# Attention over 32 batches on one core: probabilities of two units weighed together, strip by strip

## The chip, the core and the metric

The kernel runs on one core of one Trainium2 chip. The metric is the device time of one execution in microseconds, a median of several. In what follows PE is TensorE's matmul, PEld its weight load, DVE VectorE, ACT ScalarE, POOL GpSimd and SP SyncE.

## What is computed

A gated block over x of 32 batches x 128 rows x 1024 columns, with a context of the same shape. Cut to what matters here:

```python
def proj(x, W, bias):                       # q, k and v: 16 heads x 4 superpositions of width 16
    y = (x @ W.T + bias).reshape(b, s, H, dk, M)
    return jnp.transpose(y, (0, 2, 1, 3, 4))
qh, kh, vh = (interfere(proj(...)) for q, k, v)
scores  = jnp.einsum('bhqdm,bhkdm->bhqkm', qh, kh) / math.sqrt(dk)
weights = jax.nn.softmax(scores, axis=3)
out = jnp.einsum('bhqkm,bhkdm->bhqdm', weights, vh)      # "weighing"
x = x + tanh(g_xattn) * (out @ Wo.T + bo)
x = x + tanh(g_ffn) * router_block(layernorm(x))         # 64 experts, the best 8
```

So each batch has 64 small attentions (16 heads x 4 superpositions, called heads from here on), each of 128 queries, 128 keys and a width of 16.

## The kernel before, in words

Three stages write q, k and v to memory; the fourth, `attention_output_stage`, does all the rest and is the one that the change touches. A batch's 64 heads are cut into 16 **units** of 4 heads. The stage is written out as **steps**, one per unit, on every engine: in step u an engine does its part of unit u, or of an earlier unit by a fixed lag, and beside it some part of the batch before (output projection, layernorm, router). A pass of the loop holds two batches, that is 32 steps; the first six batches and the last two are written out ahead of and behind the loop. The steps of a batch are numbered 0 to 15 here.

The way of one unit, in order:

- PE `score` (L814), in step u: two matmuls into one of two banks `pS`. It waits until ACT has done the exponentials of the unit two before.
- DVE `maximum` (L1034), in step u, then ACT `exponentials` (L924), four of them, in step u.
- DVE `invert` (L1039) one step later, and POOL `normalise` (L996).
- PE `transpose` (L822), in step u + 5: four transposes into one of two banks `pP`.
- the **copy** of `pP` into `probT`, in step u + 5: DVE (L1044), but for units 5, 10 and 15 of a batch ACT (L931). There are two buffers `probT`; a copy waits until the unit two before has been weighed (`summed`).
- PE `weigh` (L835), in step u + 6: four heads against the masked values `vm`, each giving 32 columns, added up in pairs in one strip of 32 partitions of `pO`. The profile counts two matmul instructions for each head, eight for each unit.

In a step PE does score, transpose, in 12 of the 16 steps four matmuls of the output projection (`project`, L848, "y" below), and then weigh. Behind weigh come, in odd steps alone, the transposes of the normalised rows (L861, steps 11 and 13), the router (L869, step 15), two small transposes (L875 in step 1, L879 in step 5) and the mix of the experts (L887, steps 7 and 9). Steps 0, 7, 8 and 15 have no y.

DVE does in a step: maximum, invert, copy, and then what the batch before asks for: the low part of the attention rows and the residual (L1050, L1057, steps 7 and 15), statistics (L1064, steps 0 and 7), logits (L1091 to L1093, step 2), the choice of the best experts (L1099 to L1112, step 4), a scaling (L1119, step 5), the last sum (L1126, steps 8 and 10) and the norm (L1068, L1071, L1077, steps 8 and 10). ACT does in a step: its copy, if it has one, then copies for the batch before, the exponentials, and the high part of the attention rows (L937, steps 6 and 14).

The line that decides when a buffer of `probT` may be written, on DVE and on ACT alike:

```python
wait(dve, summed, U - 1)
nc.vector.tensor_copy(probT[u % 2][:, :, :], pP[u % 2][:, :, :]).then_inc(copied, 1)
```

Of the kernel before, what the change touches and what calls it, by code (L numbers as in the profile page):

```python
# [17 lines left out]
ACT = mybir.ActivationFunctionType  # L18
AX = mybir.AxisListType

P = 128
# [6 lines left out]
PAIRS = HE // 2  # L28
PR = 2 * DK
# [7 lines left out]
def wait(engine, semaphore, value):  # L37

    if not (isinstance(value, int) and value <= 0):
        engine.wait_ge(semaphore, value)  # L40
# [546 lines left out]
def attention_output_stage(nc, k, q_hi, q_lo, k_hi, k_lo, v, x, out):  # L587
# [10 lines left out]
    UH = HE // 2  # L598
# [3 lines left out]
    QR = 3 * PR  # L602
    LOADS = 9
    RING = 8
    T_LAG, PV_LAG = 5, 6
    ACT_COPIES = (5, 10, 15)
    halves = D // BANK
    CH = BANK // P
    TERMS = 3 * KC
    Y_STEPS = 6  # L610
    HU = UB // 2
# [31 lines left out]
    with ExitStack() as ctx:  # L643
        def sb(name, shape, dt=F32):
            return ctx.enter_context(nc.sbuf_tensor(f"at_{name}", shape, dt))

        def ps(name, shape):
            return ctx.enter_context(nc.psum_tensor(f"at_{name}", shape, F32))

        def sem(name):  # L650
            return nc.alloc_semaphore(f"at_{name}")
# [4 lines left out]
        vm = [sb(f"vm{n}", [P, KC * PAIRS, 2, PR]) for n in range(2)]  # L656
        nmax = sb("nmax", [P, RING, UH])
        den = sb("den", [P, RING, UH])
        rden = sb("rden", [P, RING, UH])
        prob = [sb(f"prob{n}", [P, UH, P]) for n in range(RING)]  # L660
        probT = [sb(f"probT{n}", [P, UH, P]) for n in range(2)]
        att = [[sb(f"att{n}_{part}", [P, KC, P], F32R) for part in ("hi", "lo")] for n in range(2)]
        xr = [sb(f"xr{n}", [P, D]) for n in range(2)]
        xn = [sb(f"xn{n}", [P, D]) for n in range(2)]
# [18 lines left out]
        pP = [ps(f"pP{n}", [P, UH, P]) for n in range(2)]  # L683
        pO = [ps(f"pO{n}", [P, CH, P]) for n in range(2)]
# [11 lines left out]
        transposed, summed = sem("transposed"), sem("summed")  # L696
        copied, copied_act = sem("copied"), sem("copied_act")
        att_hi, att_lo = sem("att_hi"), sem("att_lo")
# [10 lines left out]
        def due(i, u, at):  # L709

            if (u - at) % UB:
                return None
            ahead = (u - at) // UB
            b = i * ROUND + ahead
            if isinstance(b, int) and not 0 <= b < B:
                return None
            return b, ahead % 2

        def unit_due(i, u, lag):


            U = i * STEPS + u - lag
            if isinstance(U, int) and not 0 <= U < B * UB:
                return None
            ahead = (u - lag) // UB
            return U, (u - lag) % UB, i * ROUND + ahead, ahead % 2

        def rounds(engine, step):

            n = B // ROUND  # L730
            for i in range(PEELED):
                for u in range(STEPS):
                    step(i, u)
            with engine.Fori(PEELED, n - 1) as i:
                for u in range(STEPS):
                    step(i, u)
            for i in range(n - 1, n):
                for u in range(STEPS):
                    step(i, u)
            for u in range(DEPTH - UB + 1):  # L740
                step(n + u // STEPS, u % STEPS)

        def wait_copied(engine, b, u):

            if u in ACT_COPIES:
                engine.wait_ge(copied_act, b * len(ACT_COPIES) + ACT_COPIES.index(u) + 1)
            else:
                engine.wait_ge(copied, b * (UB - len(ACT_COPIES)) + u + 1 - sum(c < u for c in ACT_COPIES))
# [57 lines left out]
        def _(pe):  # L806
# [11 lines left out]
            def transpose(U, u, b, s):  # L818
                pe.wait_ge(normed, U + 1)
                wait_unit_copied_before(pe, U, u, b, 2)  # L820
                for h in range(UH):
                    last = nc.tensor.transpose(pP[u % 2][:, h, :], prob[u % RING][:, h, :], k.ident[:, :])  # L822
                last.then_inc(transposed, 1)

            def weigh(U, u, b, s):
                c, half = u // 2, u % 2
                wait_copied(pe, b, u)
                if u == 0:
                    pe.wait_ge(v_masked, (b + 1) * MASKS)
                if u % HU == 0:  # L830
                    wait(pe, att_lo, (b - 1) * 2 + u // HU + 1)
                for h in range(UH):
                    e = half * UH + h
                    pair, one = e // 2, e % 2
                    last = nc.tensor.matmul(pO[c // CH][pair * PR:(pair + 1) * PR, c % CH, :],  # L835
                                            vm[s][:, c * PAIRS + pair, one, :], probT[u % 2][:, h, :],
                                            start=(one == 0), stop=(one == 1))
                last.then_inc(summed, 1)

            def project(b, s, h, part):  # L840

# [75 lines left out]
        @block.scalar  # L917
        def _(act):
            def exponentials(U, u, b, s):

                act.wait_ge(maxed, U + 1)
                wait(act, transposed, U - RING + 1)
                for h in range(UH):
                    last = nc.scalar.activation(prob[u % RING][:, h, :], pS[u % 2][:, h, :], ACT.Exp,  # L924
                                                bias=nmax[:, u % RING, h:h + 1], accum_out=den[:, u % RING, h:h + 1])
                last.then_inc(exped, 1)

            def copy(U, u, b, s):
                act.wait_ge(transposed, U + 1)
                wait(act, summed, U - 1)  # L930
                nc.scalar.activation(probT[u % 2][:, :, :], pP[u % 2][:, :, :], ACT.Copy).then_inc(copied_act, 1)  # L931

            def take_att(b, s, h):

                act.wait_ge(summed, b * UB + (h + 1) * HU)
                wait(act, projected, (b - 1) * 2)
                nc.scalar.activation(att[s][0][:, h * CH:(h + 1) * CH, :], pO[h][:, :, :], ACT.Copy).then_inc(att_hi, 1)  # L937

            def copy_n(b, h):
                act.wait_ge(n_turned, b * 2 + h + 1)  # L940
                if h == 0:
                    wait(act, lt_done, b)
                nc.scalar.activation(xnT[:, CH * h:CH * (h + 1), :], pZ[:, :].rearrange("p (c t) -> p c t", t=P),
                                     ACT.Copy).then_inc(n_copied, 1)

            def copy_lt(b):
                act.wait_ge(lt_done, b + 1)
                wait(act, l_turned, b)
                nc.scalar.activation(logitT[:, :], pZ[:, 0:P], ACT.Copy).then_inc(lt_copied, 1)

            def router_exponentials(b):
                act.wait_ge(neg_max, b + 1)
                nc.scalar.activation(expo[:, :], logit[:, 1, :], ACT.Exp, bias=neg_top[:, 0:1],
                                     accum_out=exp_sum[:, 0:1]).then_inc(router_exp, 1)

            def copy_w(b):
                act.wait_ge(w_turned, b + 1)
                wait(act, mixed, 2 * b)
                nc.scalar.activation(wT[:, :], pZ[:, 0:P], ACT.Copy).then_inc(w_copied, 1)

            def step(i, u):
                if (d := unit_due(i, u, T_LAG)) and d[1] in ACT_COPIES:
                    copy(*d)
                for h in range(halves):
                    if d := due(i, u, AT["copy_n"][h]):
                        copy_n(d[0], h)
                if d := due(i, u, AT["copy_lt"]):
                    copy_lt(d[0])
                if d := due(i, u, AT["copy_w"]):
                    copy_w(d[0])  # L970
                if d := unit_due(i, u, 0):
                    exponentials(*d)
                if d := due(i, u, AT["exp"]):
                    router_exponentials(d[0])
                for h in range(halves):
                    if d := due(i, u, AT["att"][h]):
                        take_att(*d, h)

            rounds(act, step)
# [50 lines left out]
        def _(dve):  # L1030
# [9 lines left out]

            def copy(U, u, b, s):
                dve.wait_ge(transposed, U + 1)
                wait(dve, summed, U - 1)
                nc.vector.tensor_copy(probT[u % 2][:, :, :], pP[u % 2][:, :, :]).then_inc(copied, 1)  # L1044

            def take_att(b, s, h):

# [176 lines left out]
```

## Time and profile before

| | us |
|---|---|
| median of 3 runs | 2609.39 (2607.66 to 2609.62) |
| the profiled execution, its span | 2609.7 |
| PE busy | 2426.1 (93%) |
| DVE busy | 1347.1 (52%) |
| ACT busy | 1111.8 (43%) |
| POOL busy | 729.5 (28%) |

The page of the profile cuts the span into 40 slices; the attention stage fills the last 20 or so. There PE is busy nearly all the time and DVE and ACT some seven or eight tenths. The span lies within 0.4 us of the median, so that a change of the span can be read as a change of the median.

### The profile page before, as it was taken

Reading aid. Unit: us, or ns where it says so; the run is one execution under the profiler, and the core shown is the slowest. Engines: PE = TensorE matmul, PEld = TensorE weight load, DVE = VectorE, ACT = ScalarE, POOL = GpSimd, SP = SyncE. Lnnn points to the kernel's source line nnn. Section 1 sums busy time; section 2 is a strip of 40 time slices with the busy share of each in tenths; the row PEclk is TensorE's granted clock in tenths of the full one; section 3 lists DMA queues with packets and bytes.
Section 4 is the critical chain, followed back from the end, with each engine's and each line's share of the span. In section 5 each row is a group of like instructions: output and inputs, shape, how many; then the busy total and the mean of one; then the engine's idle time right before and its main releaser. Section 6 shows DMA issues by size and latency. Waiting matters only on the chain. (4 is left out here: it accounts for less than half of the span.)

```text
span 2609.7 us, 52753 instructions
## 1 busy us (share of the span) xinstructions
PE 2426.1 (93%) x16812; PEld 1961.1 (75%) x16812; DVE 1347.1 (52%) x2933; ACT 1111.8 (43%) x4836; POOL 729.5 (28%) x910
## 2 busy tenths in 40 slices
PE   5999999999997799999499999999999999999997
PEld 4898999989997688888367776666666666666675
DVE  4221121212212534433377877778777777777785
ACT  3110111101111211211287776667676776767772
POOL 0000000000000000000165555555555555555552
PEclk9999999999999899999699999999999999999998
DMA  4222222222223233342564544544445454454431
GB/s 130 97 86 85 104 80 96 88 81 104 83 79 113 97 128 140 120 161 97 152 164 114 121 125 114 120 119 117 114 118 122 114 123 111 121 116 123 116 94 41
DMA packets 188731, 288.79 MB, mean 111 GB/s; under 512 B 28464, under 2 KB 126768, under 8 KB 188528
## 3 DMA queue, kind: packets, MB, share of 16 engines
q1 hardware_dynamic: 188000, 285.34, 37.9%
q14 instruction: 149, 1.22, 0.2%
q10 hardware_dynamic: 528, 1.34, 0.2%
q8 instruction: 54, 0.88, 0.1%
HBM read 185.92 MB, written 100.66 MB: 110 GB/s over the span
## 5 line engine op out<-in xcount | busy, mean ns | idle before, releaser
L924 ACT ACTIVATE at_prob<-at_pS,at_nmax 128x128 f32<-128x128 f32 x2048 | 724.1, 371 | 324.7 <-DVE at_nmax L1034 316.3
L996 POOL TENSOR_TENSOR at_prob<-at_prob,at_rden 128x512 f32<-128x512 f32 x512 | 547.3, 1069 | 561.6 <-DVE at_rden L1039 560.9
L1034 DVE TENSOR_REDUCE at_nmax<-at_pS 128x4 f32<-128x512 f32 x512 | 350.5, 685 | 257.4 <-PE at_pS L814 218.6
L924 ACT ACTIVATION_READ_ACCUMULATOR at_prob<-at_pS,at_nmax 128x1 f32 x2048 | 428.3, 209 | 0.0
L835 PE MATMUL at_pO<-at_probT,at_vm 128*32 128x128 f32 x4096 | 328.8, 280 | 46.8 <-DVE at_probT L1044 46.7
L835 PEld LDWEIGHTS at_pO<-at_probT,at_vm 128*32 128x32 f32 x4096 | 190.3, 109 | 212.3 <-issue 130.6
L248 POOL TENSOR_TENSOR q_rstd<-q_rstd,minus_half 128x1 f32<-128x1 f32 x32 | 17.6, 550 | 1165.1 <-DVE q_rstd L336 1165.1
L281 ACT ACTIVATE kv_st_hi<-kv_pO,kv_bias_t 128x256 fp32r<-128x256 f32 x128 | 60.6, 474 | 631.8 <-PE kv_pO L445 631.8
L822 PE MATMUL at_pP<-ident,at_prob 128*128 128x128 f32 x2048 | 310.8, 274 | 0.0
L814 PE MATMUL at_pS<-at_kbd,at_qp 96*128 96x256 f32 x1024 | 253.5, 330 | 29.1 <-ACT at_prob L924 15.5
L1044 DVE COPY at_probT<-at_pP 128x512 f32<-128x512 f32 x416 | 275.3, 662 | 2.4 <-PE at_pP L822 2.2
L814 PEld LDWEIGHTS at_pS<-at_kbd,at_qp 96*128 96x128 f32 x1024 | 161.2, 193 | 107.0 <-issue 56.5
L822 PEld LDWEIGHTS at_pP<-ident,at_prob 128*128 128x128 f32 x2048 | 239.5, 141 | 0.8 <-issue 0.6
L355 DVE SCALAR_TENSOR_TENSOR kv_st_lo<-kv_pO,kv_bias_t,kv_st_hi 128x256 fp32r<-128x256 f32 x128 | 61.9, 484 | 298.6 <-ACT kv_st_hi L281 298.6
L373 DVE TENSOR_TENSOR kv_st_n<-kv_pO,kv_bias_n 128x512 f32<-128x512 f32 x64 | 44.2, 691 | 299.5 <-PE kv_pO L455 299.5
L281 ACT ACTIVATE q_st_hi<-q_pO,q_bias_t 128x512 fp32r<-128x512 f32 x64 | 44.1, 689 | 305.9 <-PE q_pO L445 305.9
L848 PE MATMUL at_pY<-wo_hi,at_att_hi 128*128 128x512 f32 x512 | 154.5, 425 | 0.9 <-DVE at_xr L1057 0.9
L848 PE MATMUL at_pY<-wo_hi,at_att_lo 128*128 128x512 f32 x512 | 150.3, 415 | 0.0
L848 PE MATMUL at_pY<-wo_lo,at_att_hi 128*128 128x512 f32 x512 | 150.1, 415 | 0.0
L445 PE MATMUL kv_pO<-kv_actT_hi,kv_w_hi 128*128 128x256 f32 x1024 | 146.8, 286 | 1.5 <-DVE kv_actT_lo L348 1.5
L445 PE MATMUL kv_pO<-kv_actT_lo,kv_w_hi 128*128 128x256 f32 x1024 | 144.1, 283 | 0.0
L445 PE MATMUL kv_pO<-kv_actT_hi,kv_w_lo 128*128 128x256 f32 x1024 | 143.7, 283 | 0.0
(126 smaller groups left out, 3730.0 us busy)
## 6 DMA issues: line engine op xcount, KB each, us to landing
at_qp<-q_hi SPq DMA_DIRECT2D x256, 128.0 KB, 2.9
at_kbd<-k_hi SPq DMA_DIRECT2D x512, 64.0 KB, 2.9
kv_x<-in_ctx_dram SPq DMA_DIRECT2D x32, 512.0 KB, 4.8
k_hi<-kv_st_hi SPq DMA_DIRECT2D x32, 512.0 KB, 2.8
k_lo<-kv_st_lo SPq DMA_DIRECT2D x32, 512.0 KB, 3.7
v_rows<-kv_st_n SPq DMA_DIRECT2D x32, 512.0 KB, 2.7
q_x<-in_x_dram SPq DMA_DIRECT2D x32, 512.0 KB, 8.2
q_hi<-q_st_hi SPq DMA_DIRECT2D x16, 1024.0 KB, 4.4
```

What stands on the lines that cost most here:

```text
L281: nc.scalar.activation(st_hi[h][:, :, c % CH, :].bitcast(F32R), pO[c % OB][:, 0:group].rearrange("p (b t) -> p b t", t=P), ACT.Identity, b ...
L355: nc.vector.scalar_tensor_tensor(out=st_lo[h][:, :, c % CH, :].bitcast(F32R), in0=pO[c % OB][:, 0:group].rearrange("p (b t) -> p b t", t=P ...
L373: nc.vector.tensor_tensor(st_n[t][:, h * BANK:(h + 1) * BANK], pO[j % OB][:, :], bias_n[:, h * BANK:(h + 1) * BANK], ALU.add).then_inc(res ...
L445: last = nc.tensor.matmul(pO[c % OB][:, 0:group], w_parts[0][a][:, kc, c * P:(c + 1) * P], actT[s][b][:, kc, :], start=(n == 0 and kc == 0 ...
L814: last = nc.tensor.matmul(pS[u % 2][:, 2 * j:2 * j + 2, :], qp[n][:, q, c, :], kbd[n][:, :, q, c, :], start=True, stop=True)
L822: last = nc.tensor.transpose(pP[u % 2][:, h, :], prob[u % RING][:, h, :], k.ident[:, :])
L835: last = nc.tensor.matmul(pO[c // CH][pair * PR:(pair + 1) * PR, c % CH, :], vm[s][:, c * PAIRS + pair, one, :], probT[u % 2][:, h, :], st ...
L848: last = nc.tensor.matmul(pY[:, :], att[s][a][:, kc, :], k.wo_parts[c][:, kc, h * BANK:(h + 1) * BANK], start=(n == 0), stop=(n == TERMS - 1))
L924: last = nc.scalar.activation(prob[u % RING][:, h, :], pS[u % 2][:, h, :], ACT.Exp, bias=nmax[:, u % RING, h:h + 1], accum_out=den[:, u % ...
L996: nc.gpsimd.tensor_tensor(prob[u % RING][:, :, :], prob[u % RING][:, :, :], rden[:, u % RING, :].unsqueeze(2).to_broadcast([P, UH, P]), AL ...
L1034: nc.vector.tensor_reduce(nmax[:, u % RING, :], pS[u % 2][:, :, :], AX.X, ALU.max, negate=True).then_inc(maxed, 1)
L1044: nc.vector.tensor_copy(probT[u % 2][:, :, :], pP[u % 2][:, :, :]).then_inc(copied, 1)
```

## The change

`weigh` does nothing in the step of an even unit. In the step of an odd unit it waits for the copies of both units of the pair, and weighs all eight heads: first the even head of each of the four strips, then the odd head of each. Only then it raises `summed`, by two. The copies take the number of buffers from a new name, `TURNED`, which is 2, so there are two buffers as before; their wait is for `summed` at U - TURNED + 1, which is U - 1 as before. But since `summed` now rises by two at a time, the copy of an even unit waits until the pair before it has been weighed.

```diff
+    TURNED = 2
...
             def weigh(U, u, b, s):
-                c, half = u // 2, u % 2
+
+                if u % 2 == 0:
+                    return
+                c, first = u // 2, u - 1
+                wait_copied(pe, b, first)
                 wait_copied(pe, b, u)
-                if u == 0:
+                if first == 0:
                     pe.wait_ge(v_masked, (b + 1) * MASKS)
-                if u % HU == 0:
-                    wait(pe, att_lo, (b - 1) * 2 + u // HU + 1)
-                for h in range(UH):
-                    e = half * UH + h
-                    pair, one = e // 2, e % 2
-                    last = nc.tensor.matmul(pO[c // CH][pair * PR:(pair + 1) * PR, c % CH, :],
-                                            vm[s][:, c * PAIRS + pair, one, :], probT[u % 2][:, h, :],
-                                            start=(one == 0), stop=(one == 1))
-                last.then_inc(summed, 1)
+                if first % HU == 0:
+                    wait(pe, att_lo, (b - 1) * 2 + first // HU + 1)
+                for one in range(2):
+                    for pair in range(PAIRS):
+                        e = 2 * pair + one
+                        last = nc.tensor.matmul(pO[c // CH][pair * PR:(pair + 1) * PR, c % CH, :],
+                                                vm[s][:, c * PAIRS + pair, one, :],
+                                                probT[(first + e // UH) % TURNED][:, e % UH, :],
+                                                start=(one == 0), stop=(one == 1))
+                last.then_inc(summed, 2)
...
             def copy(U, u, b, s):
                 act.wait_ge(transposed, U + 1)
-                wait(act, summed, U - 1)
-                nc.scalar.activation(probT[u % 2][:, :, :], pP[u % 2][:, :, :], ACT.Copy).then_inc(copied_act, 1)
+                wait(act, summed, U - TURNED + 1)
+                nc.scalar.activation(probT[u % TURNED][:, :, :], pP[u % 2][:, :, :], ACT.Copy).then_inc(copied_act, 1)
...
             def copy(U, u, b, s):
                 dve.wait_ge(transposed, U + 1)
-                wait(dve, summed, U - 1)
-                nc.vector.tensor_copy(probT[u % 2][:, :, :], pP[u % 2][:, :, :]).then_inc(copied, 1)
+                wait(dve, summed, U - TURNED + 1)
+                nc.vector.tensor_copy(probT[u % TURNED][:, :, :], pP[u % 2][:, :, :]).then_inc(copied, 1)
```

## Rows read from the trace of the kernel before

**Rows 1.** The page: the span, and busy time by engine.

```profile
span 2609.7 us, 52753 instructions
PE 2426.1 (93%) x16812; PEld 1961.1 (75%) x16812; DVE 1347.1 (52%) x2933; ACT 1111.8 (43%) x4836; POOL 729.5 (28%) x910
```

**Rows 2.** Busy time by stretch: window, length, busy by engine (instructions), PEclk, DMA, GB/s.

```profile
1338.00:2590.00 1252.00, 1182.24 (x9392) 863.46 (x9392) 940.38 (x2197) 865.32 (x4270) 675.97 (x828) 0.99 0.46 114
...
1677.00:1681.00 4.00, 4.00 (x23) 2.73 (x20) 3.58 (x9) 2.75 (x16) 2.00 (x2) 0.57 0.46 133
```

**Rows 3.** Waits in 1338 to 2590: who waited for whom, total us, times, longest.

```profile
DVE at_nmax L1034 <- PE at_pS L814: 203.6, 210, 1.6
...
PE at_pO L835 <- DVE at_probT L1044: 46.7, 75, 2.1
DVE at_nmax L1034 <- issue: 37.8, 11, 4.0
```

**Rows 4.** Timeline of PE, one step with y (start us, length us, work).

```profile
1881.81 0.51 PE L814 MATMUL at_pS<-at_kbd,at_qp 96*128 96x256 f32 x2
1882.15 0.60 PE L822 MATMUL at_pP<-ident,at_prob 128*128 128x128 f32 x4
1882.51 1.18 PE L848 MATMUL at_pY<-wo_lo,at_att_hi 128*128 128x512 f32 x4
1883.62 0.64 PE L835 MATMUL at_pO<-at_probT,at_vm 128*32 128x128 f32 x8
1884.18 0.50 PE L814 MATMUL at_pS<-at_kbd,at_qp 96*128 96x256 f32 x2
```

**Rows 5.** The same timeline: the router's sixteen matmuls in step 15, then step 0.

```profile
1874.53 1.09 PE L869 MATMUL at_pZ<-at_xnT,routerT 128*64 128x128 f32 x16
1875.55 0.51 PE L814 MATMUL at_pS<-at_kbd,at_qp 96*128 96x256 f32 x2
```

**Rows 6.** The timeline of steps 7 and 8: weigh, mix, and a score behind the mix.

```profile
1892.96 0.64 PE L835 MATMUL at_pO<-at_probT,at_vm 128*32 128x128 f32 x8 [0.64 <-DVE at_probT L1044]
...
1893.53 0.50 PE L887 MATMUL at_pZ<-e_hi,at_wT 128*128 128x512 f32 x1
...
1893.87 0.39 PE L887 MATMUL at_pZ<-e_lo,at_wT 128*128 128x512 f32 x1
...
1894.10 0.41 PE L814 MATMUL at_pS<-at_kbd,at_qp 96*128 96x256 f32 x2
...
1894.34 0.60 PE L822 MATMUL at_pP<-ident,at_prob 128*128 128x128 f32 x4
```

**Rows 7.** Timeline of DVE in steps 3 to 7 of that batch, cut.

```profile
1883.04 0.66 DVE L1044 COPY at_probT<-at_pP 128x512 f32<-128x512 f32 x1
1884.72 0.69 DVE L1034 TENSOR_REDUCE at_nmax<-at_pS 128x4 f32<-128x512 f32 x1 [1.02 <-PE at_pS L814]
...
1885.42 0.13 DVE L1099 RECIPROCAL at_exp_sum<-at_exp_sum 128x1 f32<-128x1 f32 x1
...
1886.83 0.23 DVE L1101 MAX8 at_top<-at_score_e 128x8 f32<-128x64 f32 x1 [0.16 <-DVE at_score_e L1100]
...
1892.25 0.65 DVE L1044 COPY at_probT<-at_pP 128x512 f32<-128x512 f32 x1
1892.83 0.67 DVE L1034 TENSOR_REDUCE at_nmax<-at_pS 128x4 f32<-128x512 f32 x1
...
1893.91 0.67 DVE L1044 COPY at_probT<-at_pP 128x512 f32<-128x512 f32 x1
```

**Rows 8.** Timeline of PE and ACT in step 15 of that batch, cut.

```profile
1911.91 0.51 PE L814 MATMUL at_pS<-at_kbd,at_qp 96*128 96x256 f32 x2
...
1912.79 0.64 PE L835 MATMUL at_pO<-at_probT,at_vm 128*32 128x128 f32 x8
...
1914.38 0.51 PE L814 MATMUL at_pS<-at_kbd,at_qp 96*128 96x256 f32 x2
...
1912.89 0.60 ACT L931 ACTIVATE at_probT<-at_pP 128x512 f32<-128x512 f32 x1
...
1913.39 0.36 ACT L924 ACTIVATE at_prob<-at_pS,at_nmax 128x128 f32<-128x128 f32 x1
...
1914.66 0.22 ACT L924 ACTIVATION_READ_ACCUMULATOR at_prob<-at_pS,at_nmax 128x1 f32 x1
```

**Rows 9.** Timeline of PE in steps 9 and 10: score behind the second mix.

```profile
1898.79 0.50 PE L887 MATMUL at_pZ<-e_hi,at_wT 128*128 128x512 f32 x1 [0.28 <-DVE at_xn L1126]
...
1899.37 0.40 PE L814 MATMUL at_pS<-at_kbd,at_qp 96*128 96x256 f32 x2
```

More of the change, by code:

```diff
@@ L660, in attention_output_stage @@
         prob = [sb(f"prob{n}", [P, UH, P]) for n in range(RING)]
-        probT = [sb(f"probT{n}", [P, UH, P]) for n in range(2)]
+        probT = [sb(f"probT{n}", [P, UH, P]) for n in range(TURNED)]
         att = [[sb(f"att{n}_{part}", [P, KC, P], F32R) for part in ("hi", "lo")] for n in range(2)]
```

## The prediction

> **What bounds the kernel now.** I read the page first, then the windows of the attention stage, then its waits, then the timeline of one batch. The page shows PE busy for 93% of the span [rows 1]. In the steady part of the attention stage PE is busy for 1182 of 1252 us at a granted clock of 0.99 (that is 2.4 GHz nearly throughout), DVE for 940 and ACT for 865 [rows 2]. So PE sets most steps. The waits show where it doesn't: PE stood 46.7 us before weigh for DVE's copy, and DVE stood 37.8 us, in 11 waits of up to 4.0 us, for nothing but its own issue [rows 3]; these lie where the loop turns, at step 0 of every second batch. The timeline of a batch that the loop's turn doesn't touch, from score 0 at 1875.55 to the next at 1914.38, takes 38.83 us [rows 5, 8]. In it steps 10 to 3 run at PE's pace, with DVE waiting for the score (1.02 us in step 4 [rows 7]). From the choice of the experts in step 4 to the second mix in step 9 DVE has no room: the copy of unit 1 ends at 1892.90 [rows 7] and weigh starts at 1892.96, after 0.64 us of waiting [rows 6].
>
> **What PE saves.** Weigh runs on strips of 32 columns (128x32 weights), y, score and transpose on the full width, and PE stands between the two. From the first y matmul to weigh is 1.11 us, from weigh to the next score 0.56, from score to transpose 0.34, 2.01 in all [rows 4]. Without weigh in between I take the mix, whose matmuls have y's moving shape: from its last matmul to score 0.23, to transpose 0.24 [rows 6]. The four y matmuls last 1.18 with the last one 0.39 (the mix's), so the last starts 0.79 after the first; 0.79 + 0.23 + 0.24 = 1.26. An even step thus loses 0.75 us. An odd step weighs sixteen matmuls instead of eight. The nearest row is the router's: sixteen narrow float32 matmuls in 1.09 us [rows 5] against eight in 0.64 [rows 4], so 0.45 more. Net 0.30 us for a pair, 2.4 for a batch of eight pairs; 256 pairs x 0.30 = 77 us if PE set every step. New lengths with y: even 2.37 - 1.67 + 1.02 = 1.72, odd 2.37 + 0.45 - 0.10 = 2.72 (the 0.10 is the shorter way from score to transpose), against 2 x 2.37.
>
> **What the order of the strips is worth.** The two heads of a strip now stand four apart. The router's matmuls go to two halves of the columns by turns, and cost (1.09 - 0.64) / 8 = 0.056 us each; a unit of weigh, which changes strip once in eight, costs the same pace. So I take nothing. The other bound: if four strips ran at once, eight heads would need two rounds of 0.11 us in place of eight, 0.69 us less a pair. The Trainium skill ("TensorE: Matmul & The Clock Gate", Part 3) has three column tiles run 2.38 times as fast as one after the other, which would bring a pair's eight heads from 0.9 to about 0.4 us, an estimate; the router's row here shows no such gain from changing tiles. It is a rival below.
>
> **What the change adds: waits of copies.** With two buffers the copy of an even unit (in odd steps) can't start before the pair before it has been weighed, at the end of PE's odd step. Before, it waited for a weigh that lay a step back. Behind the waiting copy stands on DVE all of the step's rest and the next maximum; on ACT, where unit 10 is copied in step 15, the four exponentials. In a quiet step it costs nothing: DVE would have stood for the next score anyway (203.6 us in 210 waits [rows 3]), and now stands ahead of the copy; the copy starts 0.13 us after the next score, and the maximum needs the score 0.54 after it starts (1884.18 to 1884.72 [rows 4, 7]). The copy takes 0.58 of DVE (1892.25 to 1892.83 [rows 7]), so the maximum is 0.13 + 0.58 - 0.54 = 0.17 late, and PE doesn't need it for two steps. I now go through a batch, counted from score 15.
>
> Steps 15, 0, 1 (6.4 us before). Weigh starts 0.88 after score 15 [rows 8], now 0.78; sixteen matmuls end at 1.87, and ACT's copy starts at 1.92, where it started at 0.98 [rows 8]: 0.94 late. The exponentials of unit 15 ran from 1.48 to 2.97 (1913.39 to 1914.88 [rows 8]); now to 3.91. Score 1 needs them. PE is there at 2.47 + 0.45 - 0.10 + 0.70 (score and transposes of step 0, 0.34 + 0.36 [rows 4]) = 3.52, so it waits 0.44, and the stretch, which should gain, is 0.50 longer: +0.35 for step 15, -0.74 for step 0 (no y, 0.88 + 0.56 = 1.44 before [rows 4, 8], now 0.70), +0.45 for step 1, +0.44 wait.
> Steps 2 and 3: -0.30. Score 4 is 0.20 late against score 15.
> Steps 4 to 9: the copy of unit 14 (before, 1883.04, ahead of the score) now adds its 0.17, so the choice of experts starts 0.37 late, and with it everything DVE does in order until the copy of unit 1: weigh 0.37 late, 0.45 longer. The copy of unit 2 stood at 1893.91; it now needs the pair's end, 1892.96 + 0.37 + 1.09 + 0.05 = 1894.47, 0.56 late. DVE goes on in order to the sum that the second mix waits for [rows 9]; a pair of units 2 and 3 that starts 0.56 late and lasts 0.45 longer puts that mix at +0.65 (1898.43 + 1.01 against 1898.79), and score 10 too.
> Steps 10 to 14: PE sets the pace again, two pairs and an even step, -0.30 x 2 - 0.65 = -1.25.
> A batch: -1.25 + 0.65 = -0.60 us of 38.83. Where the loop turns, DVE and ACT start again up to 4 us later, and PE waits there anyway; ACT's delay falls into that and most of the +0.20 of score 4 too, so I take 0.8.
>
> **A price that no row has**: how soon a copy that stood in front of its engine starts once it is let go. I took 0.05 us. DVE's nearest stand between two dependent instructions is 0.16 [rows 7]; 0.3 is a bound from above, the low one is 0.05 (it can't start before the pair ends, so no gain). It counts in three places of a batch (ACT in step 15, DVE in steps 3 and 7). I take 0.10 more than 0.05, near the 0.16, and half of it through, since a place that is hidden by the next one passes nothing on: 0.60 - 0.15 = 0.45 without a turn (the written-out batches and every second one of the loop), 0.65 with one.
> The first two batches have few or no y steps and are set by ACT; I give them nothing. Of the other 30, 12 have a turn: 12 x 0.65 + 18 x 0.45 = 15.9 us. Span 2609.7 lies 0.3 above the median of 2609.4, so the median goes to about **2594**. All ends of the unknowns: without the extra 0.10, 12 x 0.8 + 18 x 0.60 = 20 (2589); with 0.3 in three places in full, 3 x 0.25 = 0.75 a batch less, -0.15 and 0.05, so -2 (2611).
>
> **Rivals.**
> *Strips at once.* 0.69 us less a pair removes ACT's wait in step 15 and DVE's stand in steps 3 and 7, and makes steps 10 to 14 2.5 x 0.69 = 1.7 us shorter; DVE keeps its pace in steps 4 to 9. Some 0.6 + 1.7 + 0.6 = 2.9 us a batch, 30 batches: about 2522; half the effect, 2565. For it: the strips hold different columns. Against it: the router's row [rows 5].
> *Nothing to be measured.* What steps 10 to 14 gain is lost in steps 15 to 9, with a resumption of about 0.25 us: 2605 to 2614. Measurements of this kernel can tell about 0.2%, 5.2 us.
> *Slower: the two buffers hold DVE and ACT.* DVE is busy 940 of 1252 us; a stand of some 1.2 us in each of eight odd steps is 9.6 of 38.8 us, and 75% + 25% leaves nothing. In quiet steps this is the stand that it had, but each tenth of a microsecond that the three places lose goes through step 4 to step 9. It decides from 0.6 us a batch beyond what I counted; with 1.1, 30 x 0.5 = 15 us, 2625. The Trainium skill ("Perfetto Trace Analysis", Identifying Performance Opportunities) reads a gap that repeats as too few buffers; DVE's gaps in front of maximum repeat already [rows 3], without holding PE there.
> Beside these, the clock: in 4 us around 1677 it was granted at 0.57 on average [rows 2], so partly at 1.2 GHz. More standing of PE in steps 0 to 2 could bring more such drops; each cost at most 4 x 0.43 = 1.7 us. It widens the range upward.
>
> **Chances.** Forecast 0.50 (2585 to 2603), strips 0.13 (2515 to 2575), nothing 0.18, slower 0.19 (2615 to 2640). Faster by over 0.2% is the first two, 0.63; within, 0.18; slower, 0.19. The range leaves out most of the strips' case and the end of the slower one: 2566 to 2620.
>
> **What would show it.** Weigh's rows: x16 of about 1.09 us in odd steps, none in even ones; 0.6 or less would be the strips. A score right behind y in even steps, and 1.72 us from score to score there. In odd steps DVE's copy waiting for PE at pO, and maximum no longer waiting for the score. In step 15 ACT's copy waiting for pO and score 1 waiting for ACT by about half a microsecond. Weigh of step 7 waiting over 1 us for DVE's copy, where it was 0.64. The forecast is wrong if the pair lasts well under 1 us, or if the copies come more than 0.2 us after the weigh that lets them go.

## The result and the profile after

The changed kernel takes 2531.39 us (median of four runs, 2530.16 to 2532.55) against 2608.65 before (four runs, 2607.66 to 2609.62): a ratio of 0.9706, with an interval of 0.9693 to 0.972. That is 77 us faster; the forecast was 15, and the time lies below the range's lower end of 2566. The profiled execution's span is 2530.8 us. The page of the changed kernel, cut to the span, the engines and weigh's row (the line numbers are shifted: weigh is L840, score L815, y L854, DVE's copy L1050, ACT's L937, the exponentials L930, maximum L1040):

```profile
span 2530.8 us, 52617 instructions
PE 2269.0 (90%) x16812; PEld 1889.2 (75%) x16812; DVE 1363.7 (54%) x2933; ACT 1104.9 (44%) x4836; POOL 730.6 (29%) x910
L840 PE MATMUL at_pO<-at_probT,at_vm 128*32 128x128 f32 x4096 | 167.3, 282 | 72.7 <-DVE at_probT L1050 72.7
```

PE does the same 16812 matmul instructions as before [rows 1], and is busy 157 us less. 4096 of them are weigh's; they now fill 167.3 us, which over 256 pairs is **0.65 us for sixteen**, where before eight took 0.64 [rows 4].

The steady part of the stage (stretch, length, busy us of each engine, granted clock, DMA share, GB/s), which answers to [rows 2]; its work is the same 9392 matmuls, done in 1172 us instead of 1252:

```profile
1338.00:2510.00 1172.00, 1028.67 (x9392) 793.98 (x9391) 955.36 (x2193) 858.04 (x4269) 676.41 (x827) 0.98 0.48 122
```

The waits in that stretch (who waited for whom: us in total, times, the longest), which answer to [rows 3]:

```profile
DVE at_probT L1050 <- PE at_pO L840: 87.3, 115, 1.8
...
PE at_pO L840 <- DVE at_probT L1050: 72.1, 69, 2.8
...
DVE at_nmax L1040 <- issue: 40.3, 11, 4.0
...
PE at_pS L815 <- ACT at_prob L930: 32.4, 82, 1.4
...
DVE at_nmax L1040 <- PE at_pS L815: 13.8, 50, 0.6
```

DVE's stand has moved from ahead of maximum (203.6 us before, 13.8 now) to ahead of the copy (87.3), as the forecast said. PE now waits for DVE's copies 72.1 us (46.7 before) and for ACT's exponentials 32.4. What stands at the turn of the loop, 40.3, is as it was (37.8).

The timeline of PE in one batch that the turn doesn't touch (start us, length us, work, and in brackets the idle time before it and what ended it), cut:

```profile
1838.77 0.51 PE L815 MATMUL at_pS<-at_kbd,at_qp 96*128 96x256 f32 x2
1839.12 0.60 PE L823 MATMUL at_pP<-ident,at_prob 128*128 128x128 f32 x4
1839.99 0.51 PE L815 MATMUL at_pS<-at_kbd,at_qp 96*128 96x256 f32 x2 [0.28 <-ACT at_prob L930]
...
1841.80 0.65 PE L840 MATMUL at_pO<-at_probT,at_vm 128*32 128x128 f32 x16
...
1842.46 0.48 PE L815 MATMUL at_pS<-at_kbd,at_qp 96*128 96x256 f32 x2
...
1843.13 1.18 PE L854 MATMUL at_pY<-wo_hi,at_att_hi 128*128 128x512 f32 x4
1844.15 0.40 PE L815 MATMUL at_pS<-at_kbd,at_qp 96*128 96x256 f32 x2
...
1845.86 0.64 PE L840 MATMUL at_pO<-at_probT,at_vm 128*32 128x128 f32 x16
1846.43 0.51 PE L815 MATMUL at_pS<-at_kbd,at_qp 96*128 96x256 f32 x2
...
1855.64 0.64 PE L840 MATMUL at_pO<-at_probT,at_vm 128*32 128x128 f32 x16 [1.24 <-DVE at_probT L1050]
...
1861.89 0.40 PE L815 MATMUL at_pS<-at_kbd,at_qp 96*128 96x256 f32 x2
...
1872.32 0.41 PE L815 MATMUL at_pS<-at_kbd,at_qp 96*128 96x256 f32 x2
1872.57 0.60 PE L823 MATMUL at_pP<-ident,at_prob 128*128 128x128 f32 x4
1873.10 0.65 PE L840 MATMUL at_pO<-at_probT,at_vm 128*32 128x128 f32 x16
1873.67 1.09 PE L875 MATMUL at_pZ<-at_xnT,routerT 128*64 128x128 f32 x16
1874.69 0.50 PE L815 MATMUL at_pS<-at_kbd,at_qp 96*128 96x256 f32 x2
```

The scores shown are those of steps 0, 1, 2, 3, 4, 10, 15 and the next step 0. A weigh of sixteen stands in each odd step, in the time of the old eight; in an even step the score comes right behind y (1843.13 to 1844.15). The batch takes 1874.69 - 1838.77 = 35.92 us, 38.83 before. The pair of step 7 waits 1.24 us for DVE's copy, and score 1 waits 0.28 for ACT.

Cut at the scores of steps 15, 4, 10 and 15 again, all kernels of this study compare as follows. Each number is the median over the 15 batches from the sixth on that no turn of the loop touches, read from the start times of the scores; the forecast's line is the sum of its own ledger.

| us | 15 to 3 | 4 to 9 | 10 to 14 | batch |
|---|---|---|---|---|
| before | 11.10 | 15.18 | 12.54 | 38.82 |
| forecast, change (before the extra 0.15) | +0.20 | +0.45 | -1.25 | -0.60 |
| after | 10.03 | 15.46 | 10.44 | 35.93 |
| pair head by head | 10.11 | 15.54 | 10.47 | 36.12 |
| two strips by turns | 10.09 | 15.51 | 10.46 | 36.06 |
| order of the strips alone | 11.07 | 15.17 | 12.51 | 38.75 |
| pair on two strips only | 11.29 | 15.92 | 11.23 | 38.43 |
| unit on four strips, no pair | 10.03 | 15.18 | 11.49 | 36.69 |
| four buffers | 9.92 | 15.19 | 10.43 | 35.55 |
| four buffers, ACT copies unit 1 | 9.54 | 15.26 | 10.44 | 35.23 |
| four buffers, ACT copies units 0 and 1 | 9.55 | 14.44 | 10.44 | 34.42 |

Batches with a turn go from 42.30 to 40.58 (means of eleven). The forecast counted 18 batches without a turn and 12 with one behind the first two; the trace has 19 and 11: 19 x 2.89 + 11 x 1.72 = 74 of the 77 us. Against the forecast every stretch is shorter, by 0.17 to 1.3 us. Something that all pairs share was priced too high.

### The profile page after: what moved, and what is told of

The parts are those of the page before. It is cut to its first block and busy times, and to the rows that moved or that the text cites. A ratio compares the mean times of both kernels' runs of the same rounds, so it can differ in the third digit from the quotient of the medians.

```text
span 2530.8 us, 52617 instructions
## 1 busy us (share of the span) xinstructions
PE 2269.0 (90%) x16812; PEld 1889.2 (75%) x16812; DVE 1363.7 (54%) x2933; ACT 1104.9 (44%) x4836; POOL 730.6 (29%) x910
## 3 DMA queue, kind: packets, MB, share of 16 engines
q14 instruction: 149, 1.22, 0.2%
## 5 line engine op out<-in xcount | busy, mean ns | idle before, releaser
L930 ACT ACTIVATE at_prob<-at_pS,at_nmax 128x128 f32<-128x128 f32 x2048 | 726.4, 373 | 264.3 <-DVE at_nmax L1040 260.4
L930 ACT ACTIVATION_READ_ACCUMULATOR at_prob<-at_pS,at_nmax 128x1 f32 x2048 | 432.4, 211 | 0.0
L1040 DVE TENSOR_REDUCE at_nmax<-at_pS 128x4 f32<-128x512 f32 x512 | 350.2, 684 | 70.7 <-issue 40.3
L1050 DVE COPY at_probT<-at_pP 128x512 f32<-128x512 f32 x416 | 280.0, 673 | 88.9 <-PE at_pO L840 88.2
L815 PE MATMUL at_pS<-at_kbd,at_qp 96*128 96x256 f32 x1024 | 243.1, 320 | 60.1 <-ACT at_prob L930 40.9
L815 PEld LDWEIGHTS at_pS<-at_kbd,at_qp 96*128 96x128 f32 x1024 | 173.7, 196 | 132.2 <-ACT at_prob L930 87.7
L840 PE MATMUL at_pO<-at_probT,at_vm 128*32 128x128 f32 x4096 | 167.3, 282 | 72.7 <-DVE at_probT L1050 72.7
L840 PEld LDWEIGHTS at_pO<-at_probT,at_vm 128*32 128x32 f32 x4096 | 97.9, 110 | 156.7 <-issue 94.2
L854 PE MATMUL at_pY<-wo_hi,at_att_hi 128*128 128x512 f32 x512 | 156.8, 429 | 0.9 <-DVE at_xr L1063 0.9
L854 PE MATMUL at_pY<-wo_lo,at_att_hi 128*128 128x512 f32 x512 | 151.0, 417 | 0.0
L854 PE MATMUL at_pY<-wo_hi,at_att_lo 128*128 128x512 f32 x512 | 150.2, 415 | 0.0
L355 DVE SCALAR_TENSOR_TENSOR q_st_lo<-q_pO,q_bias_t,q_st_hi 128x512 fp32r<-128x512 f32 x64 | 48.0, 750 | 181.2 <-ACT q_st_hi L281 181.2
```

What stands on the lines that cost most here:

```text
L355: nc.vector.scalar_tensor_tensor(out=st_lo[h][:, :, c % CH, :].bitcast(F32R), in0=pO[c % OB][:, 0:group].rearrange("p (b t) -> p b t", t=P ...
L815: last = nc.tensor.matmul(pS[u % 2][:, 2 * j:2 * j + 2, :], qp[n][:, q, c, :], kbd[n][:, :, q, c, :], start=True, stop=True)
L854: last = nc.tensor.matmul(pY[:, :], att[s][a][:, kc, :], k.wo_parts[c][:, kc, h * BANK:(h + 1) * BANK], start=(n == 0), stop=(n == TERMS - 1))
L1040: nc.vector.tensor_reduce(nmax[:, u % RING, :], pS[u % 2][:, :, :], AX.X, ALU.max, negate=True).then_inc(maxed, 1)
L1050: nc.vector.tensor_copy(probT[u % TURNED][:, :, :], pP[u % 2][:, :, :]).then_inc(copied, 1)
```

## The experiments

The question was why sixteen matmuls take what eight took. The change does two things to weigh at once: it puts the heads of a strip four apart in the queue, and it has four strips in play at a time where a unit had two. Each ratio below is to the kernel before, run beside it: 2608.15 us for four of the kernels, and 2604.9 us, on another chip, for the pair on two strips only, the unit on four strips and the last two.

**Is it the order? The pair, head by head.** The two heads of a strip stand next to each other again.

```diff
-                for one in range(2):
-                    for pair in range(PAIRS):
+                for pair in range(PAIRS):
+                    for one in range(2):
```

> Two units are still weighed together, but head by head (strip 0, 0, 1, 1, 2, 2, 3, 3). Theory 1, neighbours on different strips run together: that is gone, weigh's rows (sixteen matmuls) grow from 0.65 to about 1.09 us, and the time goes to what the prediction worked out for a pair of 1.09 us, 2585 to 2603. Theory 2, the gain comes from having half as many stretches of narrow matmuls and their order is worth nothing: the rows stay at 0.65 and the time at 2531 within 5.

Measured: 2536.13 us, ratio 0.9724 [0.9707, 0.974], 0.1 us above what theory 2 had (2531 within 5). Weigh on its page:

```profile
L840 PE MATMUL at_pO<-at_probT,at_vm 128*32 128x128 f32 x4096 | 173.0, 282 | 73.6 <-DVE at_probT L1050 73.5
```

173.0 / 256 = 0.68 us a pair, 0.03 more than after. The order in the queue is worth some hundredths; theory 1, that it is the order, falls. The Trainium skill ("TensorE: Matmul & The Clock Gate", Part 3, The mechanism) has matmuls start and end strictly in the order of the program. If a strip's four matmuls held up all behind them, this order would need twelve waits of 0.11 us a pair, some 1.3 us ahead of the last one, an estimate from the spacing below; the 0.68 that was measured speaks against such a hold-up here.

**The order alone, without pairs.** In the kernel before, a unit's heads go strip a, strip b, strip a, strip b.

```diff
-                for h in range(UH):
+                for h in (0, 2, 1, 3):
```

> The kernel before, each unit weighed for itself in its own step, but its four heads in the order strip a, b, a, b. Theory 1: four matmuls run together where two did, weigh's rows (eight matmuls) shrink from 0.64 to about 0.42 us, 0.22 us in each of the steps that PE sets (about 10 of 16), none in steps 4 to 9: 2.2 us a batch, 2535 to 2560. Theory 2: rows 0.64, 2609 within 5. A third theory, that all four strips must be in the queue: rows 0.64, 2609.

Measured: 2607.81 us, ratio 0.9996 [0.9986, 1.0006]. Its weigh fills 324.8 us (0.63 a unit, as before), so the order does nothing here either, as theory 2 and the third theory had it:

```profile
L835 PE MATMUL at_pO<-at_probT,at_vm 128*32 128x128 f32 x4096 | 324.8, 280 | 48.7 <-DVE at_probT L1044 48.7
```

**Two strips by turns.** The pair's heads in the order 0, 1, 0, 1, 2, 3, 2, 3 of the strips.

```diff
-                for one in range(2):
-                    for pair in range(PAIRS):
-                        e = 2 * pair + one
+                for e in (0, 2, 1, 3, 4, 6, 5, 7):
+                    pair, one = e // 2, e % 2
```

> Two units weighed together, the heads in the order strip 0, 1, 0, 1, 2, 3, 2, 3. If two strips at a time are all that runs together: rows of sixteen matmuls stay at 0.65, 2531 within 5. If a longer cycle over all four strips matters: rows of 0.8 to 1.09 us, 2560 to 2600.

Measured: 2534.23 us, ratio 0.9712 [0.9696, 0.9729]; weigh takes 170.8 / 256 = 0.67 us a pair:

```profile
L839 PE MATMUL at_pO<-at_probT,at_vm 128*32 128x128 f32 x4096 | 170.8, 281 | 72.4 <-DVE at_probT L1049 72.2
```

Three orders of the same pair lie within 0.03 us. The start times of weigh's single matmuls in the trace (median ns from one to the next, over the units or pairs of the steady part) suggested the next theory. Two rows of the kernel before stand beside them, the router's sixteen and the four transposes of a unit:

```
before           13 120 13 96 13 96 13
after            7 7 7 113  7 7 7 89  7 7 7 89  7 7 7
head by head     13 14 13 93  13 13 13 69  13 13 13 69  13 13 13
router, before   7 153 7 102 7 103 6 103 7 103 7 102 7 102 7
transposes       112 108 108
```

Weigh's matmuls start in groups, twos before and fours now, about 0.11 us from group to group, whatever the order. A group is as large as the number of strips that the matmuls go to. The router's, on two halves of the columns, start in twos as well; the transposes, on the full width, one by one. Theory 3 thus says: strips run beside each other, a strip's own matmuls one behind the other at 0.11 us, and the length of weigh is set by **the matmul instructions per strip**. A unit before had eight on two strips, four each; a pair has sixteen on four, four each. The next two kernels change that number alone.

**The pair on two strips only.** All heads of a pair go to two strips instead of four: eight instructions per strip.

```diff
+                        whole = isinstance(b, int) and b < 2
+                        strip = pair if whole else pair % 2
-                        last = nc.tensor.matmul(pO[c // CH][pair * PR:(pair + 1) * PR, c % CH, :],
+                        last = nc.tensor.matmul(pO[c // CH][strip * PR:(strip + 1) * PR, c % CH, :],
-                                                start=(one == 0), stop=(one == 1))
+                                                start=(one == 0 and pair == strip),
+                                                stop=(one == 1 and (whole or pair >= 2)))
```

> The changed kernel, but from the third batch on all eight heads of a pair are added into two of the four strips (0, 1, 0, 1 and so on), so that the other two strips keep old sums: the attention's output is not the reference's. Theory 3: strips run beside each other and a strip's own matmuls one behind the other at 0.11 us, whatever the order in the queue. Then eight matmuls a strip instead of four: weigh's rows 1.08 us, and the time is the one that the prediction gave to a pair of 1.09 us, 2585 to 2603. Theory 2, that sixteen narrow matmuls in one run go at twice the pace of eight wherever they write: rows 0.65, 2531 within 5.

Measured: 2593.01 us, ratio 0.9956 [0.9939, 0.9972] to 2604.9 beside it. A pair in the timeline of PE:

```profile
1888.39 1.07 PE L842 MATMUL at_pO<-at_probT,at_vm 128*32 128x128 f32 x16
```

With the pair at 1.07, about what the forecast had taken (1.09), the kernel gains 11.9 us, where the forecast said 15.4; the batch gains 0.39, where it said 0.45. Theory 2 falls. Given that one row, most of the ledger is borne out: score 2 to score 3 takes 1.70 us and score 3 to score 4 takes 2.71 (forecast 1.72 and 2.72), ACT's copy in step 15 starts 1.95 behind score 15 (forecast 1.92), all medians of the batches without a turn. The three stretches move by +0.19, +0.74 and -1.31, forecast +0.20, +0.45 and -1.25: steps 4 to 9 were priced too low, by 0.29, of which the extra 0.15 covers half.

**A unit on four strips, without pairs.** The kernel before, with each unit's four heads on four strips instead of two: two instructions per strip, the same steps and the same waits.

```diff
-                    last = nc.tensor.matmul(pO[c // CH][pair * PR:(pair + 1) * PR, c % CH, :],
+                    last = nc.tensor.matmul(pO[c // CH][h * PR:(h + 1) * PR, c % CH, :],
-                                            start=(one == 0), stop=(one == 1))
+                                            start=(half == 0), stop=(half == 1))
```

> The kernel before, each unit weighed for itself, but its four heads written to the four strips, one each, and the next unit added on top: the sums mix the wrong heads, so the attention's output is not the reference's. Theory 3: two matmuls a strip instead of four, rows of eight matmuls shrink from 0.64 to 0.42 us; with 0.22 us less in the steps that PE sets, 2535 to 2560. Theory 2: rows 0.64, 2608 within 5.

Measured: 2549.92 us, ratio 0.9789 [0.9773, 0.9806]. A unit in the timeline of PE:

```profile
1890.10 0.43 PE L835 MATMUL at_pO<-at_probT,at_vm 128*32 128x128 f32 x8
```

Eight matmuls take 0.43 where they took 0.64. So two, four and eight instructions per strip take 0.43, 0.65 and 1.07 us: 0.105 to 0.11 for each further one. The first of these is eight matmuls, the other two are sixteen, and eight with four per strip take 0.64: the number per strip sets the time, and not the number in all. Theory 3 stands. In the quiet steps 10 to 14, five units of 0.21 less are 1.05, and the table has 12.54 - 11.49 = 1.05. Four strips without pairs are worth 55 us, pairs without four strips 12, both together 77, more than the sum: in steps 4 to 9 the long pair costs 0.74 us a batch and the short one 0.28.

Two things these kernels don't separate. Matmuls of one strip also add to one place of `pO`, so the 0.11 could belong to the place and not to the columns; the transposes, each into a place of its own, follow each other at 0.11 too, which speaks for the columns. And each matmul has its own weight load, 0.11 us long (mean 108 to 110 ns); the loads' busy time on the pages goes the same way (190.3 us before, 97.9 after, 199.8 with the pair on two strips, 81.0 with the unit on four). Whether load or matmul sets the 0.11 stays open.

**What the waits of the copies cost: four buffers.** Four buffers `probT`, so that no copy waits for the pair before; to make room, the second half of the attention rows is kept once instead of twice.

```diff
-    TURNED = 2
+    TURNED = 4
...
-        att = [[sb(f"att{n}_{part}", [P, KC, P], F32R) for part in ("hi", "lo")] for n in range(2)]
+        att = [[sb(f"att{n}_{part}", [P, CH, P], F32R) for part in ("hi", "lo")] for n in range(3)]
```

> The changed kernel with four buffers of turned probabilities instead of two, so that no copy waits for the pair before; to make room, the second half of the attention rows is kept once instead of twice (its writer waits for the projection of the batch before). If the waits of copies cost what the prediction said (ACT in step 15, DVE in steps 3 and 7; 0.4 to 0.8 us a batch), 2505 to 2520. If PE or the choice of the experts hides them, 2531 within 5. Weigh's rows 0.65 in both.

Measured: 2518.56 us, ratio 0.9656 [0.964, 0.9672], about 13 us less than after and in the range expected; a batch without a turn gains 0.38. The new place of the attention rows is in this number too. Its waits in 1338 to 2490:

```profile
DVE at_nmax L1040 <- PE at_pS L815: 103.5, 174, 1.4
...
PE at_pO L840 <- DVE at_probT L1050: 70.1, 69, 2.8
...
PE at_pS L815 <- ACT at_prob L930: 32.8, 84, 1.2
```

No copy waits for weigh any more, but PE still waits for DVE's copies (70.1) and for ACT (32.8), in total about as long as with two buffers (72.1 and 32.4). So most of these two waits is not the buffers' doing: PE now comes to score 1 and to the pair of step 7 sooner than ACT and DVE have done their steps' work.

**Taking DVE's work in steps 0 to 7 away: ACT copies unit 1 in place of unit 10.** On top of four buffers.

```diff
-    ACT_COPIES = (5, 10, 15)
+    ACT_COPIES = (1, 5, 15)
```

> The kernel with four buffers, and ACT copies unit 1 (step 6) instead of unit 10 (step 15); DVE copies unit 10. If the copy in front of the exponentials of step 15 and DVE's queue in steps 4 to 9 are the waits that are left: score 1 no longer waits some 0.4 us for ACT, weigh in step 7 comes 0.57 us sooner, 0.6 to 1.0 us a batch, 2488 to 2502. If ACT is late in step 6 or the exponentials set the pace there: 2518 within 5.

Measured: 2513.36 us, ratio 0.9649 [0.9633, 0.9665], a miss: the interval overlaps that of four buffers alone. Score 1 no longer waits (15 to 3 falls by 0.38), and the pair of step 7 doesn't either, but in steps 4 to 9 the wait only changes its place. Two scores of its timeline, those of steps 8 and 9, and what stands ahead of score 8 on DVE and ACT:

```profile
1845.62 0.51 PE L815 MATMUL at_pS<-at_kbd,at_qp 96*128 96x256 f32 x2 [0.70 <-ACT at_prob L930]
...
1847.50 0.50 PE L815 MATMUL at_pS<-at_kbd,at_qp 96*128 96x256 f32 x2 [0.94 <-POOL at_prob L1002]
...
1841.14 0.66 DVE L1050 COPY at_probT<-at_pP 128x512 f32<-128x512 f32 x1
1841.72 1.71 DVE L1125 SCALAR_TENSOR_TENSOR at_xn<-at_xn,at_w_sum,at_xr 128x1024 f32<-128x1024 f32 x1
1843.35 0.68 DVE L1040 TENSOR_REDUCE at_nmax<-at_pS 128x4 f32<-128x512 f32 x1
...
1844.06 0.37 ACT L930 ACTIVATE at_prob<-at_pS,at_nmax 128x128 f32<-128x128 f32 x1 [0.73 <-DVE at_nmax L1040]
```

A score waits for ACT's exponentials alone, so the 0.94 is ACT's too, although the row names POOL. Score 8 needs those of unit 6. ACT was not late there with the copy that it took on: it stood 0.73 us for DVE's maximum of unit 6. On DVE this maximum comes behind the copy of unit 0 and the scaling (L1125); the copy of unit 1 came behind the maximum, so that taking it away brings this chain forward by nothing. The expectation had counted how much DVE gives up, and not at which place of its queue.

**And unit 0 too.**

```diff
-    ACT_COPIES = (5, 10, 15)
+    ACT_COPIES = (0, 1, 5, 15)
```

> As the one before, and ACT copies unit 0 (step 5) too. If DVE alone sets steps 4 to 9, another 0.57 us a batch at most: 2472 to 2490. If ACT's own queue takes over there: not below the one before, or above it.

Measured: 2492.3 us, ratio 0.9569 [0.9553, 0.9585], just above the 2472 to 2490 that was expected, and the fastest kernel of this study. Score 7, the pair of step 7 and score 9 in its timeline of PE, in a batch without a turn, and the scaling of the same batch with POOL's `normalise` beside it:

```profile
1905.98 0.51 PE L815 MATMUL at_pS<-at_kbd,at_qp 96*128 96x256 f32 x2 [0.21 <-ACT at_prob L930]
...
1906.85 0.65 PE L840 MATMUL at_pO<-at_probT,at_vm 128*32 128x128 f32 x16
...
1909.92 0.50 PE L815 MATMUL at_pS<-at_kbd,at_qp 96*128 96x256 f32 x2 [0.94 <-ACT at_prob L930]
...
1904.38 1.25 DVE L1125 SCALAR_TENSOR_TENSOR at_xn<-at_xn,at_w_sum,at_xr 128x1024 f32<-128x1024 f32 x1
...
1904.54 1.99 POOL L1002 TENSOR_TENSOR at_prob<-at_prob,at_rden 128x512 f32<-128x512 f32 x1 [2.89 <-DVE at_rden L1045]
```

Steps 4 to 9 fall from 15.26 to 14.44, by 0.82, where the expectation allowed 0.57 at most for one copy. The rest comes from the scaling: it takes 1.25 us here and 1.71 in all the other kernels. Here it starts ahead of POOL's `normalise`, as no copy stands in front of it, and `normalise` takes 1.99 instead of 1.04; in the others `normalise` starts some 0.41 us ahead of it. So it is in all 29 batches of each kernel in which the two meet. From the maximum of unit 5 to that of unit 6 it is 1.86 us (1903.69 to 1905.55) instead of 2.90 (1840.45 to 1843.35): about 0.58 by the copy and 0.46 by the scaling, of which 0.82 reach PE. DVE's work ahead of the maximum of unit 6 held these steps; ACT's exponentials still hold score 9 by 0.94. A kernel in which ACT takes unit 0 and not unit 1 was not run.

## Why the prediction was wrong, point by point

**The length of a pair: the step that failed.** "The nearest row is the router's: sixteen narrow float32 matmuls in 1.09 us" [rows 5]. Measured 0.65. The router's matmuls go to two halves of the columns, eight instructions to each, and by the pace found here (four per strip 0.65, each further one 0.105) eight take 0.65 + 0.42 = 1.07: that row already was two tiles beside each other with eight instructions each. The trace of the kernel before shows it in the starts of its matmuls, which come in twos some 0.11 us apart. Weigh of a unit, four on each of two strips, was so too. Its reading as "shows no such gain from changing tiles" compared two rows that both had two tiles at once. The quantity to carry over was the instructions per tile, four in the unit [rows 4] and four in the pair, which gives 0.64. So the "0.45 more" of an odd step was 0.01, and score 3 to score 4 takes 2.28 us (1844.15 to 1846.43) where 2.72 was forecast. This one term accounts for the miss: by the ratios the kernel with the pair on two strips, 1.07, is 65 us slower than the changed one, and the forecast was 62 off.

**"So I take nothing" for the strips.** The term was mis-sized: 0.42 us a pair (1.07 to 0.65) hangs on four strips at once. The order, which the text took for the question, is worth 0.00 to 0.03. The rival *strips at once* named 2522, with 2.9 us less a batch, and 2531 came, with 2.89. That it came so near is luck, as its parts were others: it took two rounds of 0.11 for a pair in place of eight, where four remain, and so a pair of 0.40 us, where 0.65 came; it had 1.25 + 1.7 = 2.95 less in steps 10 to 14, which became 2.10 shorter; and it let DVE keep its pace in steps 4 to 9, which became 0.28 longer. What it named for itself, that the strips hold different columns, was right. The Trainium skill ("TensorE: Matmul & The Clock Gate", Part 3) has three column tiles run 2.38 times as fast as one after the other; here four strips do sixteen matmuls 1.65 times as fast as two (1.07 / 0.65), so the trace agrees that they run beside each other.

**What an even step saves: right.** 1.72 us from score to score was forecast; in the batch above score 2 is at 1842.46 and score 3 at 1844.15, that is 1.69. In the kernel before it was 2.35 (median of the batches without a turn), so going to the strips and back, and weighing there, cost PE about the time that was read from [rows 4, 6].

**Where the copies wait: right in place, near in size, and in step 15 for another reason.** DVE's copies of steps 1 and 3 wait for the pair before, in the timeline of DVE:

```profile
1842.58 0.69 DVE L1050 COPY at_probT<-at_pP 128x512 f32<-128x512 f32 x1 [0.56 <-PE at_pO L840]
...
1846.63 0.69 DVE L1050 COPY at_probT<-at_pP 128x512 f32<-128x512 f32 x1 [0.74 <-PE at_pO L840]
```

They start 0.13 us after the pair's end (1845.86 + 0.64 to 1846.63). That is the price "that no row has"; the forecast took 0.15 in the end, and let half of what this is above 0.05 through. In step 15, ACT's copy and what stands around it:

```profile
1873.27 0.60 ACT L943 ACTIVATE at_att_hi<-at_pO 128x512 fp32r<-128x512 f32 x1
1873.87 0.60 ACT L937 ACTIVATE at_probT<-at_pP 128x512 f32<-128x512 f32 x1
1874.36 0.36 ACT L930 ACTIVATE at_prob<-at_pS,at_nmax 128x128 f32<-128x128 f32 x1
```

It starts 1.55 us after score 15, where the forecast said 1.92; with the longer pair on two strips it is 1.95. But here the copy follows straight behind the high part of the attention rows, which ends at 1873.87, and with four buffers it starts at 1.42: only 0.13 is the buffers'. ACT itself comes later to this place, since PE comes sooner to score 15: the high part starts 0.95 behind score 15 (1872.32 to 1873.27), 0.28 before (1911.91 to 1912.19). Score 1 comes 1.22 us behind score 0 (1874.69 to 1875.91), where 0.70 was reckoned for PE alone (and is measured once ACT copies unit 1 in place of unit 10), so it is held 0.52, forecast 0.44. With four buffers it is still held 0.41. The size was met, the buffers are 0.11 of it.

**Step 7: the size hit, the reason only in part.** "Over 1 us" was forecast and 1.24 measured, but with four buffers the pair of step 7 waits as long. DVE's own work from the choice of experts on is the bound, as [rows 6, 7] had it; a faster PE only comes to it sooner. The buffers cost 15.46 - 15.19 = 0.27 us in steps 4 to 9 and 0.11 in steps 15 to 3.

**The turn of the loop: wrong by some half a microsecond.** With the pair on two strips, batches with a turn go from 42.30 to 42.10 us, where the forecast had 0.65 less. Beside the main term this is 11 x 0.45 = 5 us.

**The slower rival** had DVE and ACT held by the two buffers until nothing was left. The stands are there, but in quiet steps they only replace the stand ahead of maximum, as the forecast argued. What the forecast said of the clock did come, against the gain: in the steady part PE was granted 1.2 GHz for 41 us in ten stretches, 17 us in five before, and nine of the ten lie in steps 1 and 2 behind a turn, where PE's longest stand ahead of weigh grew from 2.1 to 2.8 us. At half the pace that is at most 12 us, about what the eleven batches with a turn gain less than others (11 x 1.17 = 13 us). No run here separates the two.

## What to carry to other kernels

For narrow matmuls, count the instructions that fall on each strip of columns, not the instructions of the group: strips run beside each other, and the longest strip sets the time. Before a price is taken from the nearest row, ask how many tiles that row has in play; a row that already runs two at once can't show what two at once is worth. Where PE gets faster, the next bound is the work of another engine over several steps. Moving a part of it helps when that part stands ahead of what the next engine waits for: one copy behind the maximum of unit 6 gave nothing in steps 4 to 9, one ahead of it 0.82 us.

## What had not been expected of the hardware

- Sixteen float32 matmuls with 128x32 weights take 0.65 us on four strips and 1.07 on two; eight take 0.43 on four and 0.64 on two.
- The order of such matmuls in the queue is worth at most 0.03 us in sixteen: two heads of one strip next to each other don't hold up the strips behind them. Which strip each recorded start belongs to can't be seen in the trace, so how TensorE does this stays open.
- A DVE operation over 128x1024 (the scaling) takes 1.71 us when POOL's `normalise` started first and 1.25 when it starts first itself; POOL's then takes 1.99 in place of 1.04. With no `normalise` beside it the scaling takes 1.28. Which starts first is all that was seen to differ; what the two share isn't shown.
